# Twelve of sixteen recurrent state transposes go from TensorE and ScalarE to transposing DMAs, and the four engine orders are made anew

**Trace summary.** The page is one execution under the profiler, slowest core; times in us unless marked ns, Lnnn a source line. Parts: engine busy times, 40 slices in busy tenths (PEclk is TensorE's granted clock), DMA queues, the critical chain, the costliest instruction groups (busy, mean ns, idle before and its releaser), DMA issues.

```text
span 246.0 us, 5689 instructions; the slowest of 8 cores (243.9 to 246.0 us)
## 1 busy us (share of the span) xinstructions
...
## 2 busy tenths in 40 slices
...
GB/s 133 210 235 143 3 0 3 1 1 4 0 4 0 3 3 0 0 3 1 4 0 3 0 1 3 0 3 1 0 3 1 3 0 0 3 0 1 3 43 129
DMA packets 9951, 5.82 MB, mean 24 GB/s; under 512 B 321, under 2 KB 9793, under 8 KB 9922
## 3 DMA queue, kind: packets, MB, share of 16 engines
...
## 4 chain that ended last, share of the span: by engine, by line
PE 82%; DVE 8%; ACT 4%; issue 3%; POOL 1%; DVEq 0%; ACTq 0%; POOLq 0%
PE banks L512 14%; PE banks L514 14%; PE banks L513 14%; PE banks L656 12%; PE banks L645 5%; PE banks L764 3%; PE banks L751 3%; PE banks L524 2%; DVE logit L1328 2%; PE banks L624 2%; PE banks L698 2%; PE banks L533 1%; PE banks L709 1%; PE banks L544 1%; PE banks L588 1%
## 5 line engine op out<-in xcount | busy, mean ns | idle before, releaser
L919 ACT ACTIVATE prob<-prob,negmax 128x128 f32<-128x128 f32 x128 | 49.8, 405 | 0.1
L1134 POOL TENSOR_TENSOR prob<-prob,rowinv 128x512 f32<-128x512 f32 x30 | 34.0, 1152 | 10.2 <-DVE rowinv L1352 10.0
L656 PE MATMUL banks<-u_t,probT 128*128 128x128 f32 x256 | 31.3, 277 | 0.0
L656 PEld LDWEIGHTS banks<-u_t,probT 128*128 128x128 f32 x256 | 30.1, 192 | 1.3 <-DVE probT L1358 0.2
L1328 DVE CUSTOM_DVE_ANT_0 logit<-banks,l_mask_t 128x128 f32<-128x128 f32 x128 | 28.0, 284 | 1.0 <-PE banks L624 1.0
L1182 POOL TENSOR_TENSOR hs_lo<-hs,hs_hi 128x512 f16<-128x512 f32 x10 | 12.5, 1251 | 30.0 <-DVE hs_hi L1506 12.0
L919 ACT ACTIVATION_READ_ACCUMULATOR prob<-prob,negmax 128x1 f32 x128 | 26.1, 204 | 0.0
L512 PE MATMUL banks<-agg_hi_t,wih_hi 128*128 128x512 f16 (+1 forms) x63 | 23.2, 369 | 0.4 <-DVE agg_lo_t L1445 0.4
L512 PE MATMUL banks<-hs_hi,whh_hi 128*128 128x512 f16 (+1 forms) x63 | 23.2, 369 | 0.1
L514 PE MATMUL banks<-hs_hi,whh_lo 128*128 128x512 f16 (+1 forms) x63 | 23.2, 369 | 0.0
L514 PE MATMUL banks<-agg_hi_t,wih_lo 128*128 128x512 f16 (+1 forms) x63 | 23.2, 369 | 0.0
...
## 6 DMA issues: line engine op xcount, KB each, us to landing
xw<-in_x SPq DMA_DIRECT2D x4, 256.0 KB, 7.0
adj_in<-in_adj SPq DMA_DIRECT2D x4, 256.0 KB, 7.5
out<-xw ACTq DMA_DIRECT2D x3, 256.0 KB, 2.4
...
fc_sb<-in_fc SPq DMA_DIRECT2D x2, 256.0 KB, 6.0
...
```

What stands on the lines that cost most here:

```text
L656: last = mm(bank_of(st)[:, 0:D], probT[:, b % RPT, cols(h)], u_t[:, b % RU, cols(h)], start=(h == 0), stop=(h == HEADS - 1))
L919: a.activation(prob[:, b % RP, cols(h)], prob[:, b % RP, cols(h)], ACT.Exp, scale=sign, bias=negmax[:, b % RP, h:h + 1], accum_out=rowsum[ ...
L1134: p.tensor_tensor(four(prob[:, b % RP, c]), four(prob[:, b % RP, c]), rowinv[:, b % RP, 4 * half:4 * half + 4].unsqueeze(2) .broadcast_to( ...
```

**Starting point.**

| stretch of core 7, us | PE busy | DVE busy | ACT busy | POOL busy | PE clock | DMA share |
|---|---|---|---|---|---|---|
| 0 to 20 | 20.00 | 7.95 | 8.70 | 8.00 | 0.83 | 0.79 |
| 20 to 160 (sum of four) | 135.31 | 131.95 | 130.99 | 95.46 | 1.00 | 0.01 to 0.05 |
| 160 to 235 | 74.47 | 67.57 | 59.43 | 20.38 | 1.00 | 0.01 |
| 235 to 246 | 6.75 | 7.95 | 3.65 | 4.85 | 1.00 | 0.33 |

**Computes.**

```python
h = relu(layernorm(x)); x = x + gat_8_heads(h, adj)      # L0
h = relu(layernorm(x)); x = x + gat_1_head(h, adj)       # L1
h = relu(layernorm(x)); x = x + gin_mlp(h, adj)          # L2
h = relu(layernorm(x))                                   # L3, five recurrent layers:
for l in range(5):
    m = einsum('bnd,de->bne', h, weight[l])
    agg = einsum('bij,bid->bjd', adj != 0, m)
    r = sigmoid(agg @ Wir.T + h @ Whr.T + b); z = sigmoid(agg @ Wiz.T + h @ Whz.T + b)
    n = tanh(agg @ Win.T + b_in + r * (h @ Whn.T + b_hn))
    h = (1 - z) * n + z * h
x = x + h
```

**Modification.** Steps 3, 4 and 7 to 16 transpose their state by one DMA each, issued by SyncE; steps 1, 17, 18 and 19 stay with TensorE and ScalarE. The two 16-bit tiles of the state become the halves of one tile, `hs16`, so that one transposing DMA reads both (128 x 1024 of two bytes, 256 KB) and writes a place of `nat`. Three semaphores' worth of setup waits become one. The orders of the four engines, with their banks, are new throughout, the ones of the first 150 us too; also which of two engines does a shared step (HI, LO, HW, ZD, PT, U, LK and others).

```diff
+    "sync": """
+        T:3 T:4 T:7 T:8 T:9 T:10 T:11 T:12 T:13 T:14 T:15 T:16
+    """,
...
+        nat_sent = [signal(f"nat_sent{n}", 16) for n in range(RN)]
+        by_dma = [st[1] for st in sync_order]
+        by_tensor = [s for s in GRU_LATER if s not in by_dma]
...
+        def nat_of(s):
+
+            if s in by_tensor:
+                return nat_kept.at(by_tensor.index(s))
+            return nat_sent[s % RN].at([t for t in by_dma if t % RN == s % RN].index(s))
...
-        hs_hi = sb("hs_hi", [128, S, W4], f16)
-        hs_lo = sb("hs_lo", [128, S, W4], f16)
+        hs16 = sb("hs16", [128, S, 2, W4], f16)
+        hs_hi, hs_lo = hs16[:, :, 0], hs16[:, :, 1]
...
+                for st in sync_order:
+                    s = st[1]
+                    l, g = GRU_STEPS[s]
+                    sp.wait_ge(*h_hi.at(GRU_AT[l - 1, g]))
+                    sp.wait_ge(*h_lo.at(GRU_AT[l - 1, g]))
+                    if s >= RN:
+                        sp.wait_ge(*agg_ready.at(s - RN))
+                    sp.dma_start_transpose(nat[:, s % RN, :].rearrange("p (c d) -> p c d", d=D),
+                                           hs16[:, g, :, :].rearrange("p t c -> p (t c)"))\
+                        .then_inc(nat_sent[s % RN].sem, 16)
...
-                        pe.wait_ge(*(nat_first_lo.at(g) if l == 0 else nat_kept.at(GRU_LATER.index(min(s, LAST)))))
+                        pe.wait_ge(*(nat_first_lo.at(g) if l == 0 else nat_of(min(s, LAST))))
```

The middle of TensorE's order, steps 11 to 15, before and after:

```diff
-        GI:10@7 GH:11@5 AG:11@4 GU:10@7 GU:11@6 GR:11@7 T:12@6 T:13@4 GI:11@3 GH:12@7 AG:12@6 GH:13@5 AG:13@4 GR:12@3
-        GI:12@6 GU:12@2 GI:13@7 GU:13@4 T:14@6 GR:13@2 AG:14@3 GH:14@6 T:15@4 T:16@2 GR:14@5 GI:14@7 AG:15@4 AG:16@2
+        GI:8@6 GU:8@7 GH:9@2 AG:9@3 GH:10@7 AG:10@6 GR:9@1 GI:9@3 GU:9@6 GU:10@2 GR:10@3 GI:10@6 AG:11@3 GH:11@2
+        GR:11@7 GI:11@6 GU:11@3 AG:12@7 GH:12@2 AG:13@6 GR:12@1 GI:12@3 GH:13@7 GU:12@1 GU:13@2 GH:14@6 GR:13@3
+        GI:13@2 AG:14@1 GH:15@3 GR:14@0 GU:14@2 GI:14@7 AG:15@0 AG:16@6 GH:16@1 GR:15@7 GI:15@6 GR:16@2 GU:15@3 XT:0@2
```

More of the change, by code:

```diff
@@ L111 @@
     "tensor": """
[L112 to L121, removed]
@@ L122 @@
-        Z:3@5 GU:3@6 H:3@5,7 GI:3@6 HT3:2@5 Y:3@7 T:4@6 GH:4@5 AG:4@7 AG:5@6 GH:5@4 GR:4@3 GR:5@5 GI:4@4 HT3:3@3
-        GU:4@2 AG:6@5 GI:5@4 GU:5@3 T:7@4 GR:6@5 GH:6@3 GH:7@4 AG:7@2 GI:6@6 GU:6@7 GH:8@3 T:8@6 GU:7@2 AG:8@7 GR:7@6
-        GR:8@5 T:9@6 T:10@7 GI:7@4 GI:8@5 AG:9@6 GU:8@4 AG:10@5 GH:9@7 GR:9@3 GI:9@4 GU:9@6 GR:10@5 GH:10@4 T:11@6
-        GI:10@7 GH:11@5 AG:11@4 GU:10@7 GU:11@6 GR:11@7 T:12@6 T:13@4 GI:11@3 GH:12@7 AG:12@6 GH:13@5 AG:13@4 GR:12@3
-        GI:12@6 GU:12@2 GI:13@7 GU:13@4 T:14@6 GR:13@2 AG:14@3 GH:14@6 T:15@4 T:16@2 GR:14@5 GI:14@7 AG:15@4 AG:16@2
@@ L127 @@
-        GU:14@3 GH:15@6 GR:15@4 GU:15@2 GI:15@3 GR:16@6 GI:16@7 T:17@3 GH:16@6 GH:17@2 AG:17@4 XT:0@3 GU:16@6 GU:17@7
-        T:18@6 GR:17@4 AG:18@5 GI:17@6 T:19@4 GH:18@0 GR:18@2 AG:19@1 GU:18@7 GI:18@6 AG:20@1 GH:19@0 GR:19@7 GR:20@6
-        GH:20@1 GI:19@7 GI:20@2 GU:19@6 GU:20@3 XT:1@2 PH:3@7 XT:2@3 XT:3@2 XT:4@7
+        PH:0@0 PH:1@1 PH:2@0 PQ@1 HT:0,0@0 PB@2 PG:0@3 PG:1@2 KQ:0@0 PO@1 PS@2 U:0@3,0 S:0@4,5 HT:0,1@1 S:1@2,3
+        S:2@6,7 S:3@4,5 U:1@0,2 U:2@0,3 U:3@1,2 KQ:1@6 ADJ:0@7 PW:0@4 PW:1@5 HT:0,2@0 PT:0@6,4 PW:2@0 KQ:2@6 S:4@3,4
@@ new lines @@
+        O:0@7 PT:1@5,3 PT:2@4,0 O:1@7 S:5@0,1 S:6@4,5 O:2@3 PW:3@6 PW:4@2 PT:3@0,1 ADJ:1@4 ADJ:2@5 O:3@0 ADJ:3@4
+        PT:4@3,0 S:7@6,7 U:4@5,2 U:5@3,4 U:6@0,5 S:8@2,3 O:4@4 U:7@5,6 HT:1,0@7 PT:5@2,3 HT:0,3@0 S:9@1,2 D1:0@7
+        V1:0@3 O:5@5 KQ:3@7 PT:6@0,6 U:8@5,4 S:10@0,1 O:6@6 PT1:0@2 PT:7@4,5 PT:8@3,2 S:11@0,1 O1:0@4 O:7@3 S:12@4,5
+        U:9@2,7 U:10@0,3 O:8@2 PT:9@1,7 U:11@3,6 S:13@4,5 PT:10@0,3 U:12@7,1 O:9@6 O:10@3 PT:11@6,2 S:14@4,5 Z:0@0
+        O:11@6 U:13@2,4 H:0@3,6 U:14@0,5 HT:1,1@3 Y:0@6 D1:1@4 PT:12@5,6 PT:13@7,4 V1:1@5 S:15@6,7 HT:1,2@4 O:12@2
@@ new lines @@
+        PT1:1@3 U:15@5,6 HT3:0@7 O1:1@3 V1:2@5 D1:2@7 AG:0@2 O:13@3 GR:0@4 GH:0@7 GU:0@2 PT:14@4,7 GI:0@6 Z:1@0
+        PT:15@4,1 PT1:2@7 O:14@6 O1:2@7 H:1@2,1 O:15@0 T:1@1 Y:1@6 AG:1@7 GH:1@1 GR:1@0 Z:2@7 HT:1,3@1 GI:1@0 GU:1@6
+        D1:3@1 H:2@0,7 V1:3@1 HT3:1@0 Y:2@7 PT1:3@6 AG:2@3 O1:3@6 GH:2@2 GR:2@3 GI:2@2 GH:3@6 AG:3@3 GU:2@1 GU:3@2
+        Z:3@3 GR:3@1 H:3@0,3 GI:3@1 HT3:2@0 Y:3@3 GH:4@2 GH:5@1 AG:4@3 AG:5@0 GR:4@6 GR:5@0 HT3:3@1 GU:4@6 AG:6@1
+        GI:4@0 GI:5@7 GU:5@2 GR:6@7 GU:6@6 GH:6@2 AG:7@3 GH:7@7 GI:6@1 GR:7@2 GU:7@3 GI:7@6 AG:8@1 GH:8@3 GR:8@2
@@ new lines @@
+        GI:8@6 GU:8@7 GH:9@2 AG:9@3 GH:10@7 AG:10@6 GR:9@1 GI:9@3 GU:9@6 GU:10@2 GR:10@3 GI:10@6 AG:11@3 GH:11@2
+        GR:11@7 GI:11@6 GU:11@3 AG:12@7 GH:12@2 AG:13@6 GR:12@1 GI:12@3 GH:13@7 GU:12@1 GU:13@2 GH:14@6 GR:13@3
+        GI:13@2 AG:14@1 GH:15@3 GR:14@0 GU:14@2 GI:14@7 AG:15@0 AG:16@6 GH:16@1 GR:15@7 GI:15@6 GR:16@2 GU:15@3 XT:0@2
+        T:17@0 GI:16@6 GH:17@3 AG:17@1 GU:16@0 GR:17@6 T:18@7 GU:17@0 GI:17@6 AG:18@7 GH:18@3 T:19@0 GR:18@6 GI:18@7
+        AG:19@0 GU:18@2 AG:20@3 GR:19@6 GR:20@7 GH:19@3 GH:20@6 GI:19@0 GI:20@2 GU:19@3 GU:20@0 XT:1@2 PH:3@1 XT:2@0
@@ L130 @@
+        XT:3@1 XT:4@2
     """,
     "scalar": """
[L132 to L144, removed]
+        PF PX LA:0,0 PK:0 PK:1 HT:0,0 PQ PB PG:0 PG:1 KQ:0 PL:0 PL:1 LA:0,1 PO PS U:0,0 U:0,1 HT:0,1 LA:0,2 LK:0 U:1,0
@@ new lines @@
+        E:0 U:1,1 E:1 U:2,0 KQ:1 PW:0 PW:1 HT:0,2 E:2 LK:3 PW:2 E:3 U:3,0 PT:2,1 KQ:2 U:3,1 E:4 LK:5 PW:3 PW:4 E:5
+        X1:0 PT:4,0 LA:0,3 U:4,0 U:5,0 LK:6 U:6,0 U:6,1 E:6 HT:1,0 PT:5,0 PT:5,1 HT:0,3 E:7 E:8 PT:6,0 PT:6,1 E1:0
+        KQ:3 V1:0 PT1:0 LK:9 LK:10 E:9 E:10 X1:1 U:10,1 LK:11 PT:9,1 LK:12 E:11 LA:2,0 E:12 LK:13 Z:0 E:13 X1:2 H:0
+        HT:1,1 U:12,0 U:13,1 U:14,0 U:14,1 LK:14 PT:12,0 PT:12,1 PT:13,0 PT:13,1 E1:1 PL:2 V1:1 HT:1,2 LK:15 PT1:1 N:0
+        HT3:0 E:14 AG:0 E:15 GR:0 LA:2,1 E1:2 Z:1 V1:2 GN:0 GU:0 PT1:2 PT:15,0 PT:15,1 HI:0 H:1 X1:3 T:1 AG:1 LA:2,2
@@ new lines @@
+        GH:1 GR:1 Z:2 HT:1,3 GU:1 GN:1 H:2 N:1 E1:3 HT3:1 V1:3 PT1:3 AG:2 GH:2 GR:2 AG:3 GN:2 LA:2,3 GU:2 Z:3 GU:3
+        GR:3 HI:2 H:3 N:2 HT3:2 I:2 GN:3 AG:4 AG:5 GH:4 GH:5 GR:4 N:3 HT3:3 GR:5 I:3 HI:3 AG:6 GN:4 GN:5 GU:4 GU:5
+        GR:6 AG:7 GU:6 HI:4 GN:6 GU:7 GR:7 AG:8 GN:7 GR:8 GU:8 GN:8 AG:9 AG:10 HI:7 GR:9 GN:9 GU:9 GU:10 GR:10 HI:9
+        AG:11 GN:10 GR:11 AG:12 GN:11 GU:11 AG:13 GR:12 HI:10 HI:11 GN:12 GU:12 GU:13 HI:12 GR:13 AG:14 GN:13 GR:14
+        AG:15 AG:16 GN:14 GU:14 GR:15 GR:16 GN:15 GU:15 T:17 AG:17 GN:16 GU:16 GR:17 T:18 GU:17 AG:18 GN:17 T:19 GR:18
@@ L145 @@
+        AG:19 AG:20 GN:18 GR:19 GU:18 GR:20 GN:19 GN:20 XT:0 GU:19 GU:20 XT:1 XT:2 XT:3 XT:4
     """,
     "gpsimd": """
[L147 to L150, removed]
@@ L151 @@
-        LN:2,2 LN:1,3 LN:3,1 LA:3,1 DF:1 LO:1 XL:2 LN:2,3 LN:3,2 XL:3 LO:2 J:2 LN:3,3 J:3 LO:5 LO:6 HW:8 LO:7 ZD:9
-        HW:11 ZD:13 HW:13 HW:14 HW:15 LO:15 ZD:17 HW:17 ZD:18 ZD:20 HW:19 HW:20
+        PC LN:0,0 LN:0,1 LN:0,2 XB:0 XB:1 LN:0,3 AM:1 NM:0,0 NM:1,0 KB:1,0 KB:1,1 NM:1,1 NM:2,0 NM:2,1 AM:2 NM:3,0
+        NM:3,1 PL:0 AL:1 NM:4,0 NM:4,1 KB:2,0 KB:2,1 NM:5,0 LN:1,0 LA:1,0 NM:5,1 NM:6,0 NM:6,1 XB:2 NM:7,0 NM:7,1
+        NM:8,0 NM:8,1 KB:3,0 AM:3 KB:3,1 PL:1 XL:0 NM:9,0 NM:9,1 NM:10,0 NM:10,1 LN:2,0 XB:3 NM:11,0 NM:11,1 LN:1,1
@@ L153 @@
+        LA:1,1 NM:12,0 NM:13,0 NM:13,1 LN:1,2 LA:1,2 LN:3,0 J:0 PL:2 NM:14,0 LN:2,1 NM:14,1 NM:15,1 XL:1 LO:0 LN:2,2
+        LN:1,3 LN:3,1 LA:3,1 DF:1 LO:1 XL:2 LN:2,3 XL:3 LN:3,2 DF:3 LN:3,3 J:3 LO:3 LO:5 LO:6 ZD:7 ZD:8 LO:8 ZD:10
+        LO:11 ZD:13 HW:13 HW:14 ZD:15 LO:15 LO:16 ZD:17 HW:17 ZD:18 ZD:20 HW:19 HW:20
     """,
     "vector": """
-        LN:0,0 AL:0 AM:0 PK:1 LN:0,1 HT:0,0 PQ LN:0,2 PG:0 PG:1 KQ:0 KB:0,0 KB:0,1 S:0 S:1 PE PW:0 LN:0,3 SM:0 SM:1 PS
-        LK:1 HT:0,1 S:2 S:3 E:0 SM:2 SM:3 LK:2 U:2,1 ADJ:0 KQ:1 E:1 HT:0,2 PW:1 PT:0,0 PW:2 PT:0,1 E:2 PW:3 S:4 O:0
@@ L157 @@
[L157 to L171, removed]
+        LN:0,0 AL:0 LN:0,1 PQ AM:0 HT:0,0 LN:0,2 PG:0 PG:1 PE KQ:0 KB:0,0 KB:0,1 PS S:0 S:1 SM:0 LN:0,3 SM:1 LK:1
@@ new lines @@
+        HT:0,1 S:2 S:3 LK:2 E:0 SM:2 SM:3 NM:0,1 E:1 KQ:1 PW:0 HT:0,2 PT:0,0 PT:0,1 U:2,1 ADJ:0 PW:1 E:2 S:4 PW:2
+        PT:1,0 O:0 PT:1,1 PT:2,0 E:3 SM:4 LK:4 KQ:2 S:5 S:6 E:4 SM:5 SM:6 PT:3,0 PT:3,1 O:1 ADJ:1 PW:3 O:2 O:3 ADJ:2
+        ADJ:3 PW:4 E:5 X1:0 PT:4,1 LN:1,0 U:4,1 U:5,1 S:7 S:8 SM:7 LK:7 SM:8 HT:1,0 LK:8 E:6 U:7,0 HT:0,3 O:4 D1:0 O:5
+        U:7,1 E:7 S:9 E:8 U:8,0 U:8,1 S:10 KQ:3 PT:7,0 SM:9 PT:7,1 PT:8,0 PT:8,1 E1:0 SM:10 O1:0 S:11 E:9 O:6 O:7
+        U:9,0 U:9,1 LN:2,0 SM:11 E:10 S:12 U:10,0 SM:12 U:11,0 PT:9,0 PT:10,0 U:11,1 X1:1 PT:10,1 E:11 S:13 O:8 O:9
@@ new lines @@
+        LN:1,1 SM:13 PR PT:11,0 PT:11,1 E:12 S:14 Z:0 O:10 O:11 AE:0 AE:1 AE:2 NM:12,1 E:13 SM:14 X1:2 LN:1,2 HT:1,1
+        U:12,1 U:13,0 Y:0 D1:1 LN:3,0 S:15 LA:3,0 HT:1,2 AL:2 U:15,0 N:0 I:0 E1:1 SM:15 O:12 O1:1 LN:2,1 E:14 AG:0
+        D1:2 U:15,1 GH:0 GM:0 E:15 NM:15,0 PT:14,0 PT:14,1 GI:0 E1:2 Z:1 AE:3 DF:0 ZD:0 AL:3 HW:0 O1:2 LN:2,2 O:13
```

(15 more changed lines are left out.)

11 lines of the change are left out of this document (5 added, 6 removed).

**Forecast.** The prediction took TensorE's nearly unbroken chain from 160 to 235 us as the bound: 5.3 us of its work goes, about half is kept against the transposing DMA's latency, so 248.6 - 2.6 = 246.0 us, range 242.5 to 258.

**Effect.** Change in run time: +0.48%.

The changed kernel took 249.63 us (median; 248.66 to 250.00 without one disturbed execution of 278.55 us), the kernel before 248.24 us beside it. The ratio is 1.0048 (95% interval 1.003 to 1.0067): slower by half a per cent, where 1% faster was forecast. The profiled execution took 249.32 us, its slowest core, core 5, 247.5 us.

The account below looks back on a forecast made before the run.

Parts of the forecast that it names:

- The removed work: On TensorE, twelve steps' transposes of 0.45 us each go, freeing 5.3 us, the ceiling of the gain.
- The latency of a transpose: In the recurrence, each transposing DMA was taken as 3.5 us, against 2.4 us to landing for a plain 256 KB store.
- half of the ceiling of 5.3 us: In the recurrence, a group's return of 13.5 us against TensorE's 13.0 was said to keep about half, 2.6 us.
- The arithmetic of the return: A group's return every third step: 10 us plus 3.5 us of DMA gives 13.5 us; TensorE alone would need 13.0.
- The rival's sum: Three steps of 16 us or more against some 14.4 before; over four returns 7 us of idle TensorE, 256 us.
- The new orders of the first 150 us: Where TensorE and VectorE are both nearly full, the new orders were taken as worth nothing either way.
- The strongest rival: In the recurrence, a transposing DMA of 6 us or more gives 256 us; slower by over 0.2% had chance 0.40.

**Why the prediction was wrong.**

The forecast was 246.0 us; measured were 249.63, slower by 0.48% (0.3 to 0.67%). The main cause is that three of the twelve transposing DMAs of every core meet a load of TensorE's own code and land 0.5 to 1.8 us late, in a recurrence that has little slack for it. TensorE waits 2.2 to 4.0 us for its state, which makes the recurrent stretch 2.9 us longer on the mean of the cores, and this gives back what the shorter work had won: with the DMAs still running but nobody waiting for them the kernel took 245.62 us, and with 24 idle instructions at the start of TensorE's program, which move the loads so that one of these collisions is left, 247.26 us, both faster than before.

- The removed work: 12 x 0.45 = 5.3 us of TensorE. Right: its busy time fell from 233.2 to 227.9 us.
- The latency of a transpose, estimated at 3.5 us from a plain store's 2.4. Somewhat high for nine of twelve, which took 3.0 to 3.3 us. **The step that failed is to take one latency for all.** The loads of code were in the page of before (14 packets on the instruction queue), and were harmless there, since hardly another transfer ran in the recurrent part. Three transposes took 3.6 to 4.9 us, TensorE waited 3.8 us for them on the slowest core, and the eight cores, which had agreed within 0.1 us, spread over 1.5 us. With the code moved, other transposes were late: those of steps 4 and 8 with 42 or 60 instructions more, those of 4, 12 and 13 with 97, and with 24 those of 9 and 10 or, on three cores, that of 8 alone. The latency as such costs about 0.4 us in these orders, by an estimate: in the kernel with 24 more, two steps whose transposes met no load still waited for 0.2 us each.
- What takes half of the ceiling of 5.3 us. The prediction gave that half to the latency: the passes and products of a step were put at 10 us, and with a transpose of L us a group should come back after 10 + L = 13.5 us. This was wrong. With no wait for the transpose at all, the aggregation of step 14 follows that of step 11 after 14.2 us (193.26 to 207.47), against 15.1 before, and the stretch from the first to the last aggregation gains 2.7 of the 5.3 us. TensorE then waits 2.4 us for a pass of VectorE, `agg_lo_t`, for which it waited 0.4 us before. VectorE was busy for 65.6 of 75 us in the changed kernel and does the passes of three groups in turn, so a pass waits for its turn; the sum of 10 us had the passes alone. In the changed kernel the waits for the transposes come on top: that return takes 15.3 us (197.21 to 212.50). That the kernel without them took 245.62 us, close to the 246.0 forecast, is luck.
- The arithmetic of the return. TensorE alone was said to need 13.0 us for three steps. Three transposes of 0.45 us off the 15.1 us leave 13.7, more than the 13.5 of the latency, so by its own numbers the prediction had no reason to take off half. The rival's sum set 16 us against 14.4 where 15.1 had been read.
- The new orders of the first 150 us taken as worth nothing: as far as the runs tell, right for the first 115 us (first aggregation at 114.5 against 114.3 us, within what the same orders give from kernel to kernel). In the recurrent stretch they are worth a lot: with the DMAs in the old orders TensorE waited 8.0 us for nat and the stretch took 125.9 us, against 119.4. The last part is 0.6 us longer (11.9 against 11.3). Where nobody waited for the transposes it was 11.5, so most of it goes with the waits; how is open.
- The strongest rival, a DMA of 6 us or more: no transpose of any kernel took over 5.5 us, and most took 3.1. Its kind, latency in the returns of a group, was the right kind of loss; the size of it was an accident of where the code pages end.

The sum, as means of the cores: 2.7 us won by less work, 2.9 lost to waits for nat, of which by the estimate above some 0.4 by plain latency and 2.5 by collisions, 0.2 later at the first aggregation, 0.6 after the last, gives +1.0; the rest of the 1.4 us is that the time goes by the slowest core, whose waits are the longest.

The Trainium skill (DMA: Bandwidth & Descriptors, "Rules for kernel authors") says that a transpose next to ordinary DMAs needs nothing. That stands in a rule on keeping transposes from spoiling each other's data, and nothing here speaks against it. It is no promise on time: the transposes took 3.0 to 3.3 us alone and mostly 4.3 to 4.9 us with a 16 KB load.

What is shown: which transposes are late changes with the place of TensorE's code, and of 768 transposes all 132 that took over 3.5 us have a load of it that starts 0.8 to 3.2 us after their issue; in the one looked at closely hardly a packet starts for 1.2 us; the stretch rises and falls with what TensorE waits. Not known: why the packets stop then, and what the kernel would take without any such meeting.
